# Transposing the next input one group earlier, through a second buffer

### What does this kernel compute?

```python
def attn_a(x, wq, wk, wv, wo):           # D_HEAD 64, causal
    q = jnp.einsum('bsd,hed->bhse', x, wq)
    k = jnp.einsum('bsd,hed->bhse', x, wk)
    v = jnp.einsum('bsd,hed->bhse', x, wv)
    scores = jnp.einsum('bhse,bhte->bhst', q, k) / jnp.sqrt(64.)
    scores = jnp.where(causal_mask, -1e9, scores)
    heads = jnp.einsum('bhst,bhte->bhse', softmax(scores), v)
    return heads.transpose(0, 2, 1, 3).reshape(b, s, 16 * 64) @ wo.T

x = x + attn_a(layernorm(x), ...)
x = x + ffn(layernorm(x), ...)           # routed slots with a GRU update
x = x + attn_b(layernorm(x), ...)        # full attention, D_HEAD 8
x = x + ffn(layernorm(x), ...)
```

### Which lines change?

The steps of normalising and transposing move one group earlier. `xt` now stands ahead of `project` at the end of group 1 and writes into a new buffer `a_xhl`; a new step `renew`, a ScalarE copy in group 2, brings both halves over to `xh` and `xl`, which the first query-key product of group 3 waits for. The prologue gets the same step. The wait for the late part of the input is set to fit the earlier statistics.

```diff
@@ a_steps
-        put(g == 2 and not last, ("apply", 0))
+        put(g == 1 and not last, ("apply", 0))
         put(True, ("later", 0), ("exps", 0))
...
         put(prepare, ("vlo", 0))
-        put(g == 1 and not last, ("norm", 0))
+        put(g == 0 and not last, ("norm", 0))
+        put(g == 2 and not last, ("renew", 0))
         put(prepare, ("masks", 1))
         put(True, ("later", 1))
         put(prepare, ("max", 1))
         put(True, ("exps", 1), ("exph", 1))
-        put(g == 2 and not last, ("xt", 0))
+        put(g == 1 and not last, ("xt", 0))
         put(g == 1 and not first, ("project", 0))
...
-A_PROLOGUE = [("norm", 3, 0), ("apply", 3, 0), ("xt", 3, 0), ("qk", 3, 0), ...
+A_PROLOGUE = [("norm", 3, 0), ("apply", 3, 0), ("xt", 3, 0), ("renew", 3, 0), ("qk", 3, 0), ...
@@ build
-        xh, xl = sb("xh", [128, SEQ], F16), sb("xl", [128, SEQ], F16)
+        xhl, a_xhl = sb("xhl", [128, 2, SEQ], F16), sb("a_xhl", [128, 2, SEQ], F16)
+        xh, xl = xhl[:, 0, :], xhl[:, 1, :]
@@ a_tensor, qk
                     if g == GA - 1 and j == 0:
-                        pe.wait_ge(a_xl, b + 2)
+                        pe.wait_ge(a_renewed, b + 2)
@@ a_scalar
                 if kind == "xt":
-                    act.activation(xh[:, :], src[:, 0:SEQ], ACT.Copy).then_inc(a_xh, 1)
+                    act.activation(a_xhl[:, 0, :], src[:, 0:SEQ], ACT.Copy).then_inc(a_xh, 1)
+                elif kind == "renew":
+                    act.wait_ge(a_xl, b + 2)
+                    act.activation(xhl[:, :, :], a_xhl[:, :, :], ACT.Copy).then_inc(a_renewed, 1)
@@ a_vector
                 elif kind == "norm":
                     if isinstance(b, int) and b == 0:
+                        dve.wait_ge(x_early, 16)
+                    elif not isinstance(b, int) or b > 0:
                         dve.wait_ge(x_late, 16)
...
                     dve.wait_ge(a_xh, b + 2)
-                    dve.tensor_tensor(xl[:, :], R[fill.bank][:, 0:SEQ], xh[:, :], ALU.subtract).then_inc(a_xl, 1)
+                    dve.tensor_tensor(a_xhl[:, 1, :], R[fill.bank][:, 0:SEQ], a_xhl[:, 0, :],
+                                      ALU.subtract).then_inc(a_xl, 1)
```

More of the change, by code:

```diff
@@ L134, in b_steps @@
     return steps
-A_PROLOGUE = [("norm", 3, 0), ("apply", 3, 0), ("xt", 3, 0), ("qk", 3, 0), ("qk", 3, 1), ("lo", 3, 0),
+A_PROLOGUE = [("norm", 3, 0), ("apply", 3, 0), ("xt", 3, 0), ("renew", 3, 0), ("qk", 3, 0), ("qk", 3, 1), ("lo", 3, 0),
               ("lo", 3, 1), ("masks", 3, 0), ("max", 3, 0), ("v", 3, 0), ("vlo", 3, 0), ("masks", 3, 1), ("max", 3, 1)]
@@ L395, in build @@
         a_stats, a_rstd, a_normed = sem("a_stats"), sem("a_rstd"), sem("a_normed")
-        a_xh, a_xl = sem("a_xh"), sem("a_xl")
+        a_xh, a_xl, a_renewed = sem("a_xh"), sem("a_xl"), sem("a_renewed")
         a_hi, a_lo, a_values, a_maxrow = sem("a_hi"), sem("a_lo"), sem("a_values"), sem("a_maxrow")
```

### Where does the old version spend its time?

How to read it: one execution, slowest core, us unless ns; L and a number is a source line. 1 busy time by engine, 2 the same in 40 slices (tenths; PEclk the granted TensorE clock), 3 DMA queues, 4 the chain that set the end, 5 groups by cost and what they waited for, 6 DMA issues and landing times.

```text
span 970.7 us, 25469 instructions
## 1 busy us (share of the span) xinstructions
PE 799.1 (82%) x10228; PEld 614.3 (63%) x10228; DVE 682.4 (70%) x1560; ACT 472.6 (49%) x801; POOL 408.9 (42%) x302
## 2 busy tenths in 40 slices
PE   2899999999999999999995876668888888839655
PEld 1687777877788777877774453534555555525434
DVE  4677666676666766676664776548999999967763
ACT  1667666676666766776661423023333433315220
POOL 1445444444455444454442100018877778851000
PEclk9999999999999999999997977679999999957786
DMA  6000000000000000000000000000111111120002
GB/s 264 2 3 1 0 0 0 0 0 0 0 0 0 0 0 0 0 0 0 1 2 2 1 0 1 1 1 11 17 18 20 22 22 18 20 27 1 1 1 87
DMA packets 71586, 13.17 MB, mean 14 GB/s; under 512 B 66432, under 2 KB 70528, under 8 KB 70912
## 3 DMA queue, kind: packets, MB, share of 16 engines
q1 hardware_dynamic: 71552, 12.71, 6.0%
HBM read 8.51 MB, written 4.19 MB: 13 GB/s over the span
## 4 chain that ended last, share of the span: by engine, by line
PE 67%; DVE 19%; issue 6%; ACT 5%; POOL 3%; DMA 1%; DVEq 0%; SPq 0%; ACTq 0%; POOLq 0%
PE PS L525 6%; PE PS L482 6%; PE PS L341 6%; PE PS L342 5%; PE PS L343 5%; PE PS L418 4%; DVE b_prod L811 4%; PE PS L704 3%; PE PS L518 3%; PE PS L713 3%; PE PS L504 3%; PE PS L508 2%; PE PS L506 2%; PE PS L695 2%; PE PS L489 2%
## 5 line engine op out<-in xcount | busy, mean ns | idle before, releaser
L626 POOL TENSOR_TENSOR a_pl<-a_p,a_ph 128x1024 f16<-128x1024 f32 (+1 forms) x128 | 210.4, 1644 | 273.5 <-ACT a_ph L551 273.5
L858 POOL TENSOR_TENSOR b_w<-b_v,b_e 128x2048 f32<-128x2048 f32 x32 | 137.7, 4306 | 6.8 <-ACT b_e L773 6.8
L548 ACT ACTIVATE a_p<-PS 128x1024 f32<-128x1024 f32 (+1 forms) x128 | 103.8, 811 | 75.6 <-PE PS L489 75.5
L593 DVE TENSOR_REDUCE a_nm<-PS 128x4 bf16<-128x512 f32 (+1 forms) x128 | 121.3, 947 | 0.0
L541 ACT ACTIVATE a_qk_h<-PS 128x512 f16<-128x512 f32 x128 | 73.3, 604 | 79.5 <-PE PS L343 78.6
L551 ACT ACTIVATE a_ph<-PS 128x1024 f16<-128x1024 f32 (+1 forms) x128 | 103.0, 804 | 0.0
L811 DVE TENSOR_TENSOR b_prod<-PS,b_qt 128x512 f32<-128x512 f32 x128 | 83.0, 678 | 15.8 <-PE PS L697 15.0
L341 PE MATMUL PS<-xh,a_wqk_h 128*128 128x256 f16 x256 | 70.8, 277 | 27.1 <-DVE xl L577 26.9
L582 DVE TENSOR_TENSOR a_qk_l<-PS,a_qk_h 128x512 f16<-128x512 f32 x128 | 87.0, 681 | 2.8 <-ACT a_qk_h L541 2.8
L364 POOL TENSOR_TENSOR veps<-mv,eps 128x2 f32<-128x2 f32 (+2 forms) x40 | 7.9, 198 | 189.4 <-DVE mv L1132 137.1
L695 PE MATMUL PS<-b_kh,w_rolls 128*128 128x256 f16 x256 | 64.7, 281 | 20.6 <-DVE b_prod L811 19.7
(11 more groups left out here) (220 smaller groups left out, 2060.7 us busy)
## 6 DMA issues: line engine op xcount, KB each, us to landing
scratch_dram<-b_o SPq DMA_DIRECT2D x32, 64.0 KB, 3.5
b_y<-scratch_dram SPq DMA_DIRECT2D x16, 128.0 KB, 2.1
out_dram<-X SPq DMA_DIRECT2D x2, 1024.0 KB, 3.9
w_rest<-rest_dram SPq DMA_DIRECT2D x1, 1846.0 KB, 14.6
X<-x_dram SPq DMA_DIRECT2D x1, 1792.0 KB, 10.7
w_first<-first_dram SPq DMA_DIRECT2D x1, 1600.0 KB, 6.6
w_rolls<-rolls_dram SPq DMA_DIRECT2D x1, 512.0 KB, 15.2
X<-x_dram SPq DMA_DIRECT2D x1, 256.0 KB, 3.1
```

Of the source, the lines that this page charges most:

```text
L548: act.activation((a_p0, a_p1)[j][:, me, :, :, :].rearrange("p a h q -> p a (h q)"), TT[:, :, 0:512 - 256 * j], ACT.Exp, scale=EA ** -0.5)
L593: dve.tensor_reduce(a_nm[:, nx, j, :].rearrange("p (a h) -> p a h", a=2)[:, :, 0:2], MM[:, :, 0:256 * (j + 1)].rearrange("p a (h k) -> p a ...
L626: pool.tensor_tensor(*(n[:, g % 2, :, :, :].rearrange("p a h q -> p (a h q)") for n in (pl, p, ph)), ALU.subtract).then_inc(a_split, 1)
L858: pool.tensor_tensor(b_w8[:, j, :, :, :], rolled_values(par, j, 0, H), rolled_exps(par, j, 0, H), ALU.mult).then_inc(b_weighed, 1)
```

### How fast was the old version?

| what | value |
|---|---|
| time, median of 3 | 974.3 us |
| profiled execution, its own time | 972.47 us |
| profiled execution, its span | 970.7 us |
| busy over the span: TensorE, VectorE, ScalarE, GpSimd | 82%, 70%, 49%, 42% |
| 236 to 272 us: busy TensorE, VectorE, ScalarE, GpSimd | 34.36, 24.65, 25.09, 17.25 us of 36 |
| granted TensorE clock, 30 to 70, 200 to 308 and 440 to 503 us | 1.00 |
| granted TensorE clock, 503 to 600 us | 0.81 |
| the 32 projection matmuls of one trip (line 525, from 465.89 us) | 3.84 us |

### What was predicted before the run?

The prediction took TensorE to set the pace in the first attention, busy 34.36 of 36 us. It summed 24.6 - 1.0 - 0.7 - 6 = 17 us off 974.3, forecasting 957.5 us, between 950 and 963.

### What happened to the run time?

Faster: a run takes 1.6% less time than it did.

The changed kernel takes 960.23 us (median of 3, 959.09 to 960.92) against 974.3 us, a ratio of 0.9844 (95% interval 0.9829 to 0.9859), or 14.1 us less. A second measurement on another occasion gave 957.29 against 973.25 us, a ratio of 0.9849 (0.9829 to 0.9869).

The account below looks back on a forecast made before the run.

Parts of the forecast that it names:

- the pause that goes away: Before the fourth group TensorE waits for xl, 1.64 us per trip, 24.6 us in 15; all of it goes in 14 trips.
- the copy that was to cost nothing: ScalarE's third-group copy, 0.6 us where ScalarE idles 0.40 us, delays the next exponential by 0.2 us, expected to stay hidden.
- The main cause: First attention, set by TensorE: moving the transposes and split to the second group's end removes the wait before the fourth group.
- a copy made long before: At the fourth group's start, the first query-key product needs only this copy and no longer waits for the split.
- The statistics: Moved to the first group, they delay the second row maximum by 0.68 us; TensorE waits about 0.4 us per trip, 6 us in 15.
- the projection covers the chain: At the second group's end, the projection's matmuls, 3.84 us, cover the transposes, ScalarE's two exponentials, xh and xl.
- The first trip: It has no projection, and its second query-key product needs the bank that xl reads; 1.0 us of wait stays.
- The prologue's extra copy: Before the trips, the prologue pays for one additional copy, about 0.7 us.
- The rival of a lower clock: In the attention, denser work brings the clock to 0.95 over 470 us, costing 25 us: 982 us; slower given chance 0.03.

### Why was the prediction right?

The forecast was 957.5 us, 17 us less, against 960.23 measured, 14.1 us less: inside the range of 950 to 963. Two sizes in it missed in opposite directions, the pause that goes away and the copy that was to cost nothing, so that the closeness per trip is in part luck.

**The main cause was named and is shown.** The attention runs in trips, one for each input, of four groups of heads, and TensorE set the pace in it. It stood still once per trip, before the fourth group, while the next input's transposes were split into two float16 halves, `xh` and `xl`; with the transposes one group earlier and a second buffer to wait in it goes on. Its wait for `xl`, 24.6 us in 15 trips, fell to 0.8 us, and a trip from 30.82 to 29.68 us. With the statistics and the normalising moved but the transposes left where they were, the wait stayed at 24.6 us and the kernel took 980.81 us, against 972.16 for the kernel before on the same chip, so the gain comes from the transposes and not from the earlier statistics.

**The gross gain was mis-sized.** "All of the 1.64 us" was taken as the saving per trip. With the copy put one ScalarE step earlier and the statistics behind the row maximum, both new waits are gone and a trip takes 28.94 us, so the pause was worth 30.82 - 28.94 = 1.88 us. The profile counts its 1.64 us of idle time from the modelled end of the transposes (445.14 + 0.44), but the next matmul could have started 0.28 us after they began, as it does in the changed kernel; that gives 447.22 - 445.42 = 1.80 us. The other 0.08 us come from the new place of the transposes: from their start to the end of the projection behind them is 3.85 us (450.95 to 454.80), where the projection alone took 3.67 us (465.89 to 469.56), so that they add 0.18 us there and not 0.28. The Trainium skill (Perfetto Trace Analysis, Tensor Engine Instruction) says that TensorE's end times in a profile are a model and not an observation. The trace is in line with it: matmuls of 256 columns last 0.27 us in it and start 0.11 us apart.

**The copy was not hidden.** The prediction said that it would only bring the exponential behind it 0.2 us late, "which I expect to stay hidden". That exponential was no problem: it starts 0.33 us after the matmuls that it waits for (431.32 to 431.65), against 0.31 us before the change (444.94 to 445.25). What was left out is the copy's own reader, the first query-key product of the fourth group. ScalarE takes its queue in order, and the copy stood behind the step that reads the transposed head outputs out of PSUM (431.13 behind 430.63), so it ended at 431.75 us when TensorE could have used its result at 431.52. The product started at 431.89: 0.37 us lost per trip, of which the profile shows 0.30, 4.5 us in all. With the copy moved in front of that step, the same work on the same engine, a trip took 29.31 instead of 29.68 us and the kernel 952.61 us, a ratio of 0.9796 instead of 0.9844. The phrase "a copy made long before" was false: it was issued late. The Trainium skill (Perfetto Trace Analysis, Tensor Engine Instruction) calls the queues of ScalarE, VectorE and GpSimd strict first-in, first-out; the trace shows ScalarE's steps in the order of the program around the copy, at 430.63, 431.13 and 431.65 us.

**The statistics cost what was forecast.** The prediction put 0.4 us per trip on them, because in the first group no projection hides the later row maximum. Measured: a trip is 0.39 us shorter with the statistics behind that maximum (29.29 us), and 0.38 us longer when they alone are moved in the kernel before (31.20 us).

**That the projection covers the chain fits, but is not shown by itself.** The split is finished 1.92 us before TensorE comes to the third group. With the transposes behind the projection a trip took 0.46 us more and the kernel 964.04 us, a ratio of 0.9913. The profile puts that on another wait, for VectorE's addition of the projection, 0.43 us per trip, which the prediction did not have. Without that wait the split would have ended 0.30 us too late for the second product, so it would have held TensorE up as well. The two were not separated.

**The small terms.** The first trip kept 0.8 us of the wait where 1.0 was said. The prologue's extra copy raised TensorE's wait there from 2.3 to 2.9 us, 0.6 more where 0.7 was said.

Together, per trip: 1.88 - 0.37 - 0.39 = 1.12 us, where the trips show 1.14 and the prediction had 1.64 - 0.4 = 1.24. Near the end of the attention, the last trip's third exponential came 512.41 - 496.17 = 16.2 us earlier, close to the 17 forecast. The first feed-forward layer's first transposed block came 541.03 - 526.10 = 14.9 us earlier; the 1.3 us between went in a stretch that ran at a granted clock of 0.61 instead of 0.74. From there to the end of the span the profiled execution lost another 3.3 us (433.0 against 429.7 us), where the program is the same in both kernels. In the second profile of the changed kernel these two stretches took 28.36 us, against 28.62 before the change, and 429.3 us, so neither loss recurs.

The rival of a lower clock inside the attention did not happen: it was granted at 1.00, 2.4 GHz, from 30 to 470 us with TensorE busy 430.53 of 440 us, and also where it was busy 438.40, with the copy early and the statistics late.

### What carries over to other kernels?

Where a work-ahead step moves through a buffer, place the copy by when its reader wants it and by what stands before it in its engine's queue: 0.62 us of work cost 0.37 us in one place and nothing one step earlier. Look at each step that moves for what followed it in the old place and what follows in the new one; the statistics were free in a group with a projection of 3.84 us at its end and cost 0.4 us per trip in one without. And read a pause of TensorE from the starts of its matmuls in a group without the pause, not only from the idle time that the profile puts on a wait, which here showed 1.64 of 1.88 us.

### What did the runs show of the hardware?

ScalarE's copy of 128x512 float16 from one on-chip buffer to another took 0.62 us, as long as one that reads float32 from PSUM (0.60 us). The smaller type and the other source together made it no faster; what each does alone no run here shows.

Behind the attention TensorE is idle for a third of the time (busy 19.95 of 29.93 us), and the granted clock of one and the same stretch differs between executions. It was 0.61 and 0.74 in two profiles of the changed kernel, means between the two levels of 1.2 and 2.4 GHz, with 29.93 and 28.36 us for the same 162 matmuls. From 30 to 470 us, in the attention, the clock was 1.00 (2.4 GHz), and TensorE was busy 430.53 of 440 us. The stretch behind the attention in the second of those profiles:

```profile
497.42:525.78 28.36, 16.97 (x162) 15.59 (x163) 14.09 (x48) 4.82 (x8) 5.65 (x3) 0.74 0.00 1
```
